# Four padded DRAM tables without a bounds check in place of two tables with one, for the experts' sums

## The diff under test

The sums go to four DRAM tables of 1024 + 128 rows, in turn. The first holds the residual, the others zeros; the zeros and the padding are stored earlier, behind the load of the attention weights. The indirect add has no bounds check, so empty places add into the padding rows. At the end SyncE loads the four tables in two halves each, each as soon as its own adds have landed; VectorE adds them, and SyncE stores the two halves to `out`. Several pairs of semaphores are merged into one (`sel_ready` and `ctxT_ready` into `sel_and_ctxT`, and the like), with the same waits.

```diff
-    SUMS = 2
+    SUMS = 4
...
+            sums_in = (xf.rearrange("p (h r) d -> p h (r d)", h=2),
+                       xfT[:].rearrange("p k n -> p (k n)").rearrange("p (h n) -> p h n", h=2),
+                       xe[:].rearrange("p (h r) d -> p h (r d)", h=2),
+                       one_hot[:].rearrange("p m t n -> p (m t n)").bitcast(F32).rearrange("p (h n) -> p h n", h=2))
...
-        other_sums = nc.dram_tensor("other_sums", (TOK, DM), F32, kind="Internal").ap()
-        moe_sums = (out_rows, other_sums)
+        moe_sums = [nc.dram_tensor(f"moe_sums{a}", (TOK + CAP, DM), F32, kind="Internal").ap() for a in range(SUMS)]
...
+        def table_half(table, part):
+
+            return table[0:TOK].rearrange("(p h r) d -> p h (r d)", p=P, h=2)[:, part]
...
-            sp.dma_start(other_sums.rearrange("(t p) d -> p t d", p=P),
-                         zeros[:].unsqueeze(1).to_broadcast([P, NT, DM])).then_inc(st_rows, 16)
+            for a in range(1, SUMS):
+                sp.dma_start(moe_sums[a].rearrange("(t p) d -> p t d", p=P),
+                             zeros[:].unsqueeze(1).to_broadcast([P, NT + 1, DM])).then_inc(st_rows, 16)
+            sp.dma_start(moe_sums[0][TOK:], zeros[:]).then_inc(st_rows, 16)
...
-            sp.dma_start(out_rows.rearrange("(t p) d -> p t d", p=P), resid[:]).then_inc(st_rows, 16)
+            sp.dma_start(moe_sums[0][0:TOK].rearrange("(t p) d -> p t d", p=P), resid[:]).then_inc(st_rows, 16)
...
+            sp.wait_ge(xe_psum, NE)
+            for a in range(SUMS):
+                sp.wait_ge(st_sum[a], 16 * NE // SUMS)
+                for part in range(2):
+                    sp.dma_start(sums_in[a][:, part], table_half(moe_sums[a], part)).then_inc(ld_sums[part], 16)
+            for part in range(2):
+                sp.wait_ge(total_ready, part + 1)
+                sp.dma_start(table_half(out_rows, part), sums_in[0][:, part]).then_inc(st_out, 16)
+            sp.wait_ge(st_out, 32)
...
                 pool.indirect_dma_start(moe_sums[n_e % SUMS], bass.IndirectOffsetOnAxis(token_idx[:, n_e:n_e + 1], 0),
-                                        ye[:, n_e % RING, :], None, bounds_check=TOK - 1, oob_is_err=False,
-                                        compute_op=ALU.add).then_inc(st_sum[n_e % SUMS], 16)
+                                        ye[:, n_e % RING, :], None, compute_op=ALU.add).then_inc(st_sum[n_e % SUMS], 16)
...
-            for a in range(SUMS):
-                pool.wait_ge(st_sum[a], 16 * NE // SUMS)
-            pool.dma_start(out_rows, other_sums, accum_op=ALU.add, max_dma_last_dim=8192).then_inc(st_out, 16)
-            pool.wait_ge(st_out, 16)
...
+            for part in range(2):
+                dve.wait_ge(ld_sums[part], 16 * SUMS)
+                step(dve.tensor_tensor(sums_in[0][:, part], sums_in[0][:, part], sums_in[1][:, part], ALU.add))
+                step(dve.tensor_tensor(sums_in[2][:, part], sums_in[2][:, part], sums_in[3][:, part], ALU.add))
+                step.wait()
+                dve.tensor_tensor(sums_in[0][:, part], sums_in[0][:, part], sums_in[2][:, part],
+                                  ALU.add).then_inc(total_ready, 1)
```

More of the change, by code:

```diff
@@ L260, in flamingo_program @@
         out_rows = out.rearrange("b s d -> (b s) d")
-        other_sums = nc.dram_tensor("other_sums", (TOK, DM), F32, kind="Internal").ap()
-        moe_sums = (out_rows, other_sums)
+        moe_sums = [nc.dram_tensor(f"moe_sums{a}", (TOK + CAP, DM), F32, kind="Internal").ap() for a in range(SUMS)]
         ld_ctx, ld_proj, ld_x, ld_small = sem("ld_ctx"), sem("ld_proj"), sem("ld_x"), sem("ld_small")
         st_out = sem("st_out")
+        ld_sums = [sem(f"ld_sums{part}") for part in range(2)]
+        total_ready = sem("total_ready")
         consts = sem("consts")
-        sel_ready = sem("sel_ready")
-        ctxT_psum, ctxT_ready = sem("ctxT_psum"), sem("ctxT_ready")
+        ctxT_psum, sel_and_ctxT = sem("ctxT_psum"), sem("sel_and_ctxT")
         projT_psum, projT_ready = sem("projT_psum"), sem("projT_ready")
@@ L274, in flamingo_program @@
         delta_ready = sem("delta_ready")
-        a_exp, a_ready, diag_ready = sem("a_exp"), sem("a_ready"), sem("diag_ready")
+        a_exp, tables_set = sem("a_exp"), sem("tables_set")
+        DIAG_SET, A_SET, EDGE_SET, GAIN_SET = 1, 2, 3, 4
         ln_var_ready, ln_rstd_ready, ln_shift_ready = sem("ln_var_ready"), sem("ln_rstd_ready"), sem("ln_shift_ready")
@@ L292, in flamingo_program @@
         ld_wq, ld_wk, ld_wvo = sem("ld_wq"), sem("ld_wk"), sem("ld_wvo")
-        ld_conv, edge_ready = sem("ld_conv"), sem("edge_ready")
+        ld_conv = sem("ld_conv")
         xn3_ready, xnT_psum, xnT_ready = sem("xn3_ready"), sem("xnT_psum"), sem("xnT_ready")
-        k_psum, ksq_ready, kms_ready, keps_ready, krstd_ready, kn_ready, kT_psum, kT_ready, gain_ready = (
+        k_psum, ksq_ready, kms_ready, keps_ready, krstd_ready, kn_ready, kT_psum, kT_ready = (
             sem("k_psum"), sem("ksq_ready"), sem("kms_ready"), sem("keps_ready"), sem("krstd_ready"), [sem("kn_even_ready"), sem("kn_odd_ready")],
-            sem("kT_psum"), sem("kT_ready"), sem("gain_ready"))
+            sem("kT_psum"), sem("kT_ready"))
         wvT_psum, wvT_ready, wvo_psum, wvo_ready = sem("wvT_psum"), sem("wvT_ready"), sem("wvo_psum"), sem("wvo_ready")
@@ L315, in flamingo_program @@
             sem("xf_ready"), sem("xfT_psum"), sem("xfT_ready"), sem("logits_psum"), sem("top_ready"), sem("exps_ready"))
-        chosen_ready, place_psum, place_ready, columns_ready, numbers_psum = (
-            sem("chosen_ready"), sem("place_psum"), sem("place_ready"), sem("columns_ready"), sem("numbers_psum"))
+        chosen_ready, place_psum, place_ready, columns_numbers = (
+            sem("chosen_ready"), sem("place_psum"), sem("place_ready"), sem("columns_numbers"))
         weights_ready, hot_ready, list_psum, list_ready = (
@@ L573, in scatter @@
                 pool.indirect_dma_start(moe_sums[n_e % SUMS], bass.IndirectOffsetOnAxis(token_idx[:, n_e:n_e + 1], 0),
-                                        ye[:, n_e % RING, :], None, bounds_check=TOK - 1, oob_is_err=False,
-                                        compute_op=ALU.add).then_inc(st_sum[n_e % SUMS], 16)
-            pool.wait_ge(st_rows, 16 * 5)
+                                        ye[:, n_e % RING, :], None, compute_op=ALU.add).then_inc(st_sum[n_e % SUMS], 16)
+            pool.wait_ge(st_rows, 16 * (SUMS + 4))
             for n_e in range(RING):
@@ L614, in _ @@
             pe.wait_ge(projT_ready, 1)
-            pe.wait_ge(ctxT_ready, 2)
+            pe.wait_ge(sel_and_ctxT, 3)
             for et in range(ET):
@@ L670, in spread @@
                 last.then_inc((b_psum, c_psum)[which], 1)
-            pe.wait_ge(sel_ready, 1)
+            pe.wait_ge(sel_and_ctxT, 1)
             pe.wait_ge(bc_ready, 1)
@@ L676, in _ @@
             spread(0, 1)
-            pe.wait_ge(diag_ready, 1)
+            pe.wait_ge(tables_set, DIAG_SET)
             pe.wait_ge(sp_relu_ready, ET)
@@ L1042, in _ @@
             pe.wait_ge(weights_ready, 2)
-            pe.wait_ge(columns_ready, 1)
+            pe.wait_ge(columns_numbers, 1)
             for n_e in range(AHEAD):
@@ L1056, in _ @@
             act.wait_ge(consts, 7)
-            act.copy(sel[:], mod_ident[:].unsqueeze(2).to_broadcast([6 * NS, 2 * NS, P])).then_inc(sel_ready, 1)
+            act.copy(sel[:], mod_ident[:].unsqueeze(2).to_broadcast([6 * NS, 2 * NS, P])).then_inc(sel_and_ctxT, 1)
             for h in range(2):
                 act.wait_ge(ctxT_psum, h + 1)
-                act.copy(ctxT[:, h * HALF:(h + 1) * HALF], bank[:, h, :]).then_inc(ctxT_ready, 1)
+                act.copy(ctxT[:, h * HALF:(h + 1) * HALF], bank[:, h, :]).then_inc(sel_and_ctxT, 1)
             def values_in(g):
@@ L1098, in _ @@
             outer_in(NH // 4 - 1)
-            act.wait_ge(a_ready, 1)
+            act.wait_ge(tables_set, A_SET)
             act.wait_ge(delta_ready, ET)
@@ L1115, in decays @@
                                        ACT.Exp, scale=a_neg[:, et, bass.ds(n, 1)]).then_inc(decay_ready, 1)
-            act.wait_ge(edge_ready, 1)
+            act.wait_ge(tables_set, EDGE_SET)
             decays(0, True)
@@ L1189, in _ @@
             activations_in(1)
-            act.wait_ge(gain_ready, 1)
+            act.wait_ge(tables_set, GAIN_SET)
             ffn_tiles(0, False)
@@ L1331, in _ @@
                 last = act.copy(listed[:, :, :, c], token_i[:, c, :].unsqueeze(2).to_broadcast([P, NT, NE]))
-            last.then_inc(columns_ready, 1)
+            last.then_inc(columns_numbers, 1)
             act.wait_ge(resid3_ready, NT)
-            act.copy(bank[:, 7, 0:CAP], place_no[:]).then_inc(numbers_psum, 1)
+            act.copy(bank[:, 7, 0:CAP], place_no[:]).then_inc(columns_numbers, 1)
             normalise_tiles(1, range(EARLY, NT))
@@ L1446, in _ @@
```

(10 more changed lines are left out.)

## The program it belongs to

```python
def _moe(x, router_weight, gate_proj, up_proj, down_proj):   # E, I, TOPK = 64, 96, 8; CAP = 128
    logits = xf @ router_weight
    probs = jax.nn.softmax(logits.astype(jnp.float32), axis=-1)
    topw, topi = jax.lax.top_k(probs, TOPK)
    topw = topw / topw.sum(axis=-1, keepdims=True)
    ...
    valid = pos < CAP
    ...
    xe = jnp.zeros((E, CAP, d), x.dtype).at[se, pos].set(xf[tok], mode='drop')
    h = jax.nn.silu(jnp.einsum('ecd,edi->eci', xe, gate_proj)) * jnp.einsum('ecd,edi->eci', xe, up_proj)
    ye = jnp.einsum('eci,eid->ecd', h, down_proj)
    contrib = jnp.where(valid[:, None], ye[se, posc], 0.0) * flat_w[order][:, None]
    out = jnp.zeros((m, d), x.dtype).at[tok].add(contrib)
    return out.reshape(b, s, d)
...
x = x + jnp.tanh(g_ffn[1]) * _L1_ffn_ref(_layernorm(x, axis=-1), ...)
```

## Where the time went without the edit

| what | value |
|---|---|
| measured time | 860.3 us (858.86 to 861.03) |
| the profiled execution | span 859.0 us |
| busy share PE / PEld / DVE / ACT / POOL | 72% / 53% / 75% / 51% / 45% |
| stage of the experts | first add issued at 646.8, last at 842.5 us |
| DMA queue of GpSimd, 640 to 860 us | 16.21 MB, 42.2% of the 16 engines |
| DMA queue of SyncE, 640 to 860 us | 16.52 MB, 26.7% of the 16 engines |
| load of `x` (1024 KB) into SBUF, beside others | 7.5 us to landing |
| GB/s in the first of 40 slices (loads) | 282 |

### One profiled run, no edit

How to read it: one execution, slowest core, us unless ns; L and a number is a source line. 1 busy time by engine, 2 the same in 40 slices (tenths; PEclk the granted TensorE clock), 3 DMA queues, 4 the chain that set the end, 5 groups by cost and what they waited for, 6 DMA issues and landing times.

```text
span 859.0 us, 12720 instructions
## 1 busy us (share of the span) xinstructions
PE 616.2 (72%) x3732; PEld 457.2 (53%) x3738; DVE 643.3 (75%) x1174; ACT 442.0 (51%) x932; POOL 384.0 (45%) x285
## 2 busy tenths in 40 slices
PE   6744055765747887789999999999549666777660
PEld 3221022222233444568989989989438556666550
DVE  3699999999789999859878787897796544554200
ACT  3471024224446887587777777777614333333330
POOL 1223864544206888531101010100036888878872
PEclk9878579779778999899999999999858998988885
DMA  9200000000500000000000000001256877778754
GB/s 282 94 0 0 0 0 0 0 0 0 204 1 0 1 0 1 0 1 1 2 1 2 1 0 0 1 2 37 60 158 157 186 162 159 182 154 183 169 89 68
DMA packets 48953, 50.65 MB, mean 59 GB/s; under 512 B 6690, under 2 KB 45970, under 8 KB 48274
## 3 DMA queue, kind: packets, MB, share of 16 engines
q1 hardware_dynamic: 36482, 33.44, 13.2%
q0 software_dynamic: 12432, 16.74, 11.0%
HBM read 39.59 MB, written 12.71 MB: 61 GB/s over the span
## 4 chain that ended last, share of the span: by engine, by line
PE 30%; DVE 28%; issue 19%; POOL 9%; DMA 7%; ACT 2%; SPq 2%; DVEq 0%; POOLq 0%; ACTq 0%
PE bank L857 5%; PE bank L840 5%; PE bank L687 4%; PE bank L879 4%; PE bank L893 4%; POOL xe L569 3%; DVE scan_mem L1515 2%; POOL out L573 2%; PE bank L867 2%; DMA other_sums<-ye,token_idx 2%; DMA xe<-row_table,token_idx 2%; DVE k_ms L1612 2%; POOL other_sums L573 2%; DMA out<-ye,token_idx 2%; PE bank L1017 2%
## 5 line engine op out<-in xcount | busy, mean ns | idle before, releaser
L687 PE MATMUL bank<-scan_mem,ident 128*128 128x512 f32 x128 | 80.5, 764 | 56.4 <-DVE scan_mem L1515 56.4
L555 POOL TENSOR_TENSOR q_rstd<-q_ms,neg_half 128x4 f32<-128x4 f32 x32 | 34.6, 1090 | 162.6 <-ACT prob L1239 151.3
L1889 DVE TENSOR_TENSOR act_h<-act_g,bank 96x128 f32<-96x128 f32 x64 | 18.1, 282 | 99.3 <-ACT act_g L1349 99.3
L1508 DVE TENSOR_TENSOR_SCAN scan_mem<-scan_mem 128x1024 f32<-128x1024 f32 x32 | 88.2, 2795 | 2.2 <-ACT scan_mem L1114 0.2
L569 POOL DMA_INDIRECT xe<-row_table,token_idx x64 | 63.2, 987 | 38.2 <-DVE token_idx L1884 19.3
L687 PEld LDWEIGHTS bank<-scan_mem,ident 128*128 128x128 f32 x128 | 29.2, 241 | 91.4 <-DVE scan_mem L1515 65.1
L1110 ACT COPY silu_z<-bank 128x1024 f32<-128x1024 f32 x16 | 16.2, 1011 | 119.8 <-PE bank L668 115.2
L1873 DVE TENSOR_TENSOR one_hot<-bank,place 128x1024 bf16<-128x1024 f32 x64 | 77.0, 1215 | 1.1 <-PE bank L996 1.0
L492 POOL TENSOR_TENSOR scan_mem<-scan_mem,silu_z 128x1024 f32<-128x1024 f32 x16 | 38.8, 2423 | 75.7 <-DVE scan_mem L1508 55.4
L1239 ACT ACTIVATE prob<-bank,s_shift,q_rstd 128x256 f32<-128x256 f32 x128 | 71.7, 569 | 0.2
L1006 PE MATMUL bank<-ident,xe 128*128 128x128 f32 x128 | 34.2, 353 | 45.8 <-DMA xe<-row_table,token_idx 45.4
(11 more groups left out here) (256 smaller groups left out, 1987.8 us busy)
## 6 DMA issues: line engine op xcount, KB each, us to landing
gate_w<-in_L_ffn_gate_proj SPq DMA_DIRECT2D x16, 384.0 KB
up_w<-in_L_ffn_up_proj SPq DMA_DIRECT2D x16, 384.0 KB
down_w<-in_L_ffn_down_proj SPq DMA_DIRECT2D x16, 384.0 KB
scan_mem<-in_L_xattn_Wo SPq DMA_DIRECT2D x1, 2048.0 KB, 10.9
w_mem<-in_L_xattn_Wq SPq DMA_DIRECT2D x1, 2048.0 KB, 10.6
scan_mem<-in_L_xattn_Wv SPq DMA_DIRECT2D x1, 1024.0 KB, 5.1
resid<-in_x SPq DMA_DIRECT2D x1, 1024.0 KB, 7.5
w_mem<-in_L_ffn_w_gate SPq DMA_DIRECT2D x1, 1024.0 KB, 10.0
```

The costliest lines, as they stand in the source:

```text
L687: last = pe.matmul(bank[:, 4 + 2 * et + h, :], ident[:], read[:, par, et, h * HALF:(h + 1) * HALF], start=False, stop=end, skip_group_chec ...
L1508: dve.tensor_tensor_scan(state[:, et, :], decay[:, par, et, :], drive[:, et, :], 0.0, ALU.mult, ALU.add).then_inc(scanned, 1)
```

## Expected

The prediction took GpSimd to bound the experts' stage. From 860.3 us it took 27 for the stage and 3 for the last adds, and added 3 for the end: 833 us, range 818 to 848.

## On the chip

The kernel now needs 0.69% more time.

| | before | after |
|---|---|---|
| time, median of 5 runs (range) | 860.3 us (857.93 to 861.03) | 865.6 us (864.38 to 866.52) |
| ratio to before, 95% interval | | 1.0069 (1.0053 to 1.0084) |
| the profiled execution | span 859.0 us | span 864.3 us |
| first add issued to last add issued | 646.8 to 842.45, 195.6 us | 645.4 to 838.38, 193.0 us |
| last add issued to the end | 16.6 us | 25.9 us |

The kernel is slower by 0.7%. The second-last line shows a little gain and the last line the loss: -2.6 us in the stage, +9.3 us after the last add, and the stage begins 1.4 us earlier, which makes the 5.3 us between the spans.

A forecast was written before the change was run, and what follows sets the result against it.

The forecast's parts named there:

- GpSimd bounds the experts' stage: Experts' stage: each expert costs GpSimd a gather, an add and about 0.3 us issue behind each, 3.18 us; 64 are 203 us.
- I put the 0.60 us between them down to the check: GpSimd's indirect add: the bounds check makes it 0.60 us longer than the gather; without it at most 38 us less.
- the 27 us forecast for the stage: Experts' stage: without the check, waits on data bring an expert from 3.18 to about 2.75 us, saving 27 us.
- The limit by the DMA engines: Experts' stage: the 16 DMA engines, busy 0.75, would reach 0.92 at 2.6 us per expert, with padding rows on top.
- The gain from four tables in the last adds: End of the stage: six adds issued back to back in some 8 us instead of 11.4, 3 us less.
- The end: After the last landing: 8 us of exposed loads, VectorE adds and a 4 us store, about 16 us against 12.7, 3 more.
- The zeros for three padded tables: Earlier stores of zeros to three tables: made while the DMA queues are nearly idle, they cost nothing.
- The rival named in the prediction: GpSimd's add: the 0.60 us belong to the accumulating write, GpSimd stays at 3.18 us per expert; 866 us, chance slower 0.08.

## Review

### Why the prediction was wrong

The main cause of the outcome: four tables must be brought in at the end, and nothing was taken off GpSimd to pay for them. Behind the last add the program takes 25.9 us instead of 16.6; in front of it the stage is 2.6 us shorter. With the same padded tables, the same missing check and the same VectorE sum, but two tables, the kernel took 858.9 us, 0.9999 of the kernel before; with four the ratio is 1.0069.

- **That GpSimd bounds the experts' stage was right.** It is busy 40 of 50 us before and after, at 3.19 us per expert. When the add was replaced by a plain write, which costs GpSimd 0.60 us less, the time fell to 825.6 us, 40 us below the kernel after, with 38.4 us taken off GpSimd, which then spent 2.57 us per expert with nothing but issue gaps between its instructions.
- **The step that failed: "I put the 0.60 us between them down to the check".** The gather (0.99 us) and the add (1.59 us) differ in three things: the check, the direction, and the accumulating. The prediction gave the difference to the one that the change removes. The add takes 1587 ns without the check and 1586 ns with it put back, and 988 ns as a plain write. So it is the accumulating, and of the 27 us forecast for the stage none came. Without the check GpSimd's queue moved 16.17 MB instead of 15.03, and with the check put back the kernel took 863.3 us (1.0055 of the kernel before, where it is 1.0069 without, with intervals that overlap); whether that small difference comes from the check stays open. The Trainium skill, in "DMA: Bandwidth & Descriptors", section "SWDGE vs HWDGE vs iDMA", says that a DMA issued from GpSimd has its descriptors (the orders to the DMA engines) computed by software there, a pair for each operation. No run here shows the descriptors themselves: the traces show GpSimd's time growing with the accumulate, and in its queue 12,073 packets with adds against 5,952 with plain writes, for about 16.2 MB each. That the packets are what costs GpSimd the 0.60 us was not shown.
- **The limit by the DMA engines, put at a share of 0.92 in the stage, was never reached.** The share is 0.78 to 0.82 with the padding rows, at GpSimd's old pace. The kernel with plain writes does not test it, as their queue takes 23.8% of the engines' time between 640 and 866 us and that of the adds 42.5%.
- **The gain from four tables in the last adds was right.** 3 us were forecast, from six adds in 8 us instead of 11.4. These six take 9.3 us, and the last eight 13.1 instead of 15.9, so the gain is 2.9 us, of which 0.8 come just ahead of the six. In the middle of the stage the wait for an earlier add cost nothing, as GpSimd had its 3.19 us per expert to spend either way: the first 56 experts take 179.7 us before and 179.9 after.
- **The end was mis-sized: 3 us forecast, 9.3 measured.** What follows the last landing came to 16.2 us against 16 forecast and 12.7 before, but only because its misses cancel: 6.1 us for the last load where 8 had been reckoned, 7.1 for six additions in a row where it had two or three of 1.2, 3.0 for the store where it had 4. What was missed is that the loads delay the landing itself, 9.65 us instead of 3.82. They ran under the last adds, as forecast, and that was not free: with the loads held until all adds were in, the last add landed in 3.82 us again and the kernel took 865.6 us, the same. So the term to correct is the whole stretch from the last add's issue to the first addition: about 12 us by the forecast (3.9 to land and 8 of loads), 15.8 measured, and 16.1 with the loads held. "they all run on the same 16 DMA engines and interleave", says the Trainium skill in "DMA: Bandwidth & Descriptors", section "Rules for kernel authors"; the trace agrees, with a DMA share of 0.98 from 842 to 848 us.
- **The zeros for three padded tables cost nothing that shows, as forecast, though the DMA queues were not idle.** They took a median of 13.3 us each to land, beside the loads of the attention weights and at a DMA share of 0.90 from 218 to 240 us (0.57 before), and the largest of these loads landed after 10.7 us instead of 10.6. The experts' stage began no later than before (645.4 against 646.8 us).
- **The rival named in the prediction came true, 866 us for 865.6 measured**, and for the reason it gave: the 0.60 us belong to the accumulating write. It had a chance of 0.08. That it met the time to 0.4 us is in part luck. It took 8 us more at the end from loads at 190 GB/s, while the DMA engines moved 263 to 328 GB/s there; the late landing and the additions made up the sum.

### What to carry to other kernels

When two instructions differ in several ways, the difference in their times belongs to none of them until each was changed alone: here a check, a direction and an accumulate stood against one number, and the change removed the one that costs GpSimd nothing. More accumulation tables only pay for waits that the trace shows ending last (here 3 us at the end), while each one brings its full size as a load, and its additions, behind the last add. Transfers started early under other transfers are not hidden if those are on the critical path: look at the landing time of what they run beside.

### What was not expected of the hardware

- GpSimd spends 1.59 us on an indirect add of 128 rows of 1 KB into DRAM and 0.99 us on a plain indirect write of them; a bounds check does not change GpSimd's time (1586 against 1587 ns), though it takes the queue from 16.17 to 15.03 MB.
- The adds' queue shows twice the packets (12,073 against 5,952) and 1.8 times the DMA engines' time (42.5% against 23.8% of 226 us, gathers included: 96 against 54 us of all 16 engines) of plain writes, for about the same bytes (16.17 and 16.26 MB).
